# Set-up rearranged and the table of stage times refitted in a pipelined four-layer attention stack

## What was changed

Three things change.

1. The search for line ends. Its constants (`tri`, the new `tri_low`, `ident`, `position`) are made first, with a signal of their own (`search_made`). The lengths are laid twice side by side, so that the running sums stand on all 128 partitions; the upper 64 compare with positions 0 to 31, the lower 64 with 32 to 63, in one pass of 32 instead of two. The last matrix product takes two matmuls. The conversion of the lengths moves ahead of the split of the biases on VectorE.
2. The order of the loads. The ternary weights are issued before the biases are written back; the plugs of tiles 0 and 1 are loaded ahead of the `soon` weights, those of tile 2 ahead of the `later` weights.
3. The tables. All stage times, and with them the order on each engine where it differs, and the PSUM banks are replaced; `PERIOD` stays 489.

The core of the diff (of the tables, a few lines):

```diff
 PERIOD = 489
 PE_TIMES = """
-    l0a_kv 695, l0a_yt 695, l0a_q 702, l0a_sc 785, l0a_pt 836, l0a_pv 851, l0a_ot 875, l0a_out 889, l0f0_yt 950,
+    l0a_kv 711, l0a_yt 780, l0a_q 834, l0a_sc 855, l0a_pt 907, l0a_pv 914, l0a_ot 931, l0a_out 940, l0f0_yt 1016,
...
-    l3a_tt 2735, l3a_ot 2752, l3a_out 2768, l3f_qt 2835, l3f_hid 2867, l3g_qt 2953, l3g_out 2970
+    l3a_tt 2791, l3a_ot 2852, l3a_out 2863, l3f_qt 2896, l3f_hid 2941, l3g_qt 3022, l3g_out 3029
...
 PICK_TIMES = """
-    pick_reach 551, picks 1247
+    pick_reach 442, picks 1563
...
 SP_TIMES = """
-    l0a_dup 733, l0f0_dup 1019, l0f1_dup 1760, second 2219, first 2250, third 2411, store 3003
+    l0a_dup 0, l0f0_dup 459, l0f1_dup 642, second 1295, first 1299, third 1525, store 2202
...
 PREP_TIMES = """
-    turn0 791, turn1 901, ends 1010, scaled0 1089, scaled1 1135, scaled2 1241,
+    turn0 867, turn1 975, ends 1104, scaled0 1192, scaled1 1263, scaled2 1326,
...
 BANK_TABLE = """
-l0a_yt 5 1 l0a_ht
+l0a_yt 7 1 l0a_ht
-l0a_q 0 1 l0a_qs
+l0a_q 4 1 l0a_qs
...
             load_first(0)
             load_weights(now, "weights_now")
+            sp.dma_start(raw, d["tern"]).then_inc(signal("tern_in"), 16)
             sp.wait_ge(signal("bias_split"), 1)
...
             sp.dma_start(rows[0:4, :], mask_dram.rearrange("(m w) -> m w", m=4)).then_inc(signal("rows_in"), 16)
-            sp.dma_start(raw, d["tern"]).then_inc(signal("tern_in"), 16)
-            load_first(1)
-            load_weights(soon, "weights_soon")
             sp.wait_ge(signal("plug_made"), 1)
             sp.dma_start(plug_dram, plug_all[:]).then_inc(signal("plug_kept"), 16)
+            load_first(1)
+            sp.wait_ge(signal("plug_kept"), 16)
+            load_plug(0)
+            load_plug(1)
+            load_weights(soon, "weights_soon")
             load_first(2)
+            load_plug(2)
             load_weights(later, "weights_later")
             for i in range(3, G):
                 load_first(i)
-            sp.wait_ge(signal("plug_kept"), 16)
-            for i in range(G):
                 load_plug(i)
...
+            gp.drain().then_inc(signal("search_made"), 1)
...
+            dve.wait_ge(signal("lens_in"), 16)
+            v.tensor_copy(lens[:, 0:B], lens_i[:])
+            v.tensor_copy(lens[:, B:2 * B], lens_i[:]).then_inc(signal("lens_f"), 1)
             dve.wait_ge(signal("bias_in"), 48)
...
             dve.wait_ge(signal("cum"), 1)
-            dve.wait_ge(signal("consts"), 1)
-            ts(last[:], ps_all[0:B, 0, 0:ROW], -1.0, None, ALU.add)
+            dve.wait_ge(signal("search_made"), 1)
+            ts(last[:], ps_all[:, 0, 0:ROW], -1.0, None, ALU.add)
...
-            hit = wide_c[0:B, 0:2, :].rearrange("p g w -> p (g w)")[:, 0:ROW * 32].rearrange("p (l j) -> p l j", l=32)
-            for half in range(2):
-                lines = slice(32 * half, 32 * half + 32)
-                v.drain()
-                tt(hit, bc(last[:], 1, 32), bc(position[:, lines], 2, ROW), ALU.is_equal)
-                v.drain()
-                n = v.tensor_reduce(bound[:, lines], hit, AX.X, ALU.max)
-            n.then_inc(signal("bound"), 1)
+
+            hit = wide_c[:, 0:2, :].rearrange("p g w -> p (g w)")[:, 0:ROW * 32].rearrange("p (l j) -> p l j", l=32)
+            tt(hit, bc(last[:], 1, 32), bc(position[:], 2, ROW), ALU.is_equal)
+            v.drain()
+            v.tensor_reduce(bound[:], hit, AX.X, ALU.max).then_inc(signal("bound"), 1)
...
-            pe.wait_ge(signal("lens_f"), 1)
-            mm(ps_all[0:B, 0, 0:ROW], lens[:], tri[:], start=True, stop=True).then_inc(signal("cum"), 1)
-            pe.wait_ge(signal("bound"), 1)
-            mm(ps_all[0:ROW, 0, 0:B], bound[:], ident[0:B, 0:B], start=True, stop=True).then_inc(signal("bound_tp"), 1)
-            pe.wait_ge(signal("bound_ts"), 1)
-            mm(ps_all[0:B, 0, 0:ROW], bound_t[:], tri[:], start=True, stop=True).then_inc(signal("plug_p"), 1)
```

More of the change, by code:

```diff
@@ L49 @@
-    l2a_yt 2214, l2a_sc 2215, l2a_pt 2252, l2a_pv 2260, l2f_qt 2335, l2f_hid 2356, l2g_qt 2421, l2g_out 2437,
-    l3a_yt 2493, l3a_qkv 2493, l3a0_sc 2510, l3a1_sc 2627, l3a0_pt 2658, l3a0_pv 2683, l3a1_pt 2704, l3a1_pv 2727,
-    l3a_tt 2735, l3a_ot 2752, l3a_out 2768, l3f_qt 2835, l3f_hid 2867, l3g_qt 2953, l3g_out 2970
+    l0a_kv 711, l0a_yt 780, l0a_q 834, l0a_sc 855, l0a_pt 907, l0a_pv 914, l0a_ot 931, l0a_out 940, l0f0_yt 1016,
+    l0f0_qk 1030, l0f0_v 1149, l0f0_qkt 1163, l0f0_sc 1163, l0f0_pt 1243, l0f0_pv 1303, l0f0_ot 1359, l0f0_wo 1379,
@@ new lines @@
+    l0f0_sh 1401, l0f0_lt 1465, l0f0_hid 1495, l0f0_out 1548, l0f1_yt 1573, l0f1_qk 1609, l0f1_v 1629,
+    l0f1_qkt 1720, l0f1_sc 1819, l0f1_pt 1860, l0f1_pv 1879, l0f1_ot 1889, l0f1_wo 1897, l0f1_sh 1917, l0f1_lt 1977,
+    l0f1_hid 1995, l0f1_out 2035, l1a_yt 2058, l1a_out 2065, l1f_yt 2102, l1f_lg 2102, l1f_ot 2188, l1f_out 2196,
+    l2a_yt 2247, l2a_sc 2268, l2a_pt 2321, l2a_pv 2344, l2f_qt 2399, l2f_hid 2431, l2g_qt 2494, l2g_out 2520,
+    l3a_yt 2539, l3a_qkv 2545, l3a0_sc 2564, l3a1_sc 2658, l3a0_pt 2693, l3a0_pv 2706, l3a1_pt 2712, l3a1_pv 2760,
@@ L58 @@
-    l2f_round 2333, l2f_qts 2358, l2f_bent 2369, l2g_round 2391, l2g_qts 2431, l3a_ht 2484, l3a_q 2484, l3a_vs 2497,
-    l3a0_exp 2606, l3a0_pts 2650, l3a1_exp 2663, l3a0_os 2687, l3a1_pts 2698, l3a1_os 2709, l3a_ots 2759,
-    l3f_round 2825, l3f_qts 2856, l3f_bent 2870, l3g_round 2962, l3g_qts 2962
+    l0a_vs 772, l0a_ht 836, l0a_exp 869, l0a_pts 900, l0a_ots 937, l0f0_hs 997, l0f0_sq 1042, l0f0_vs 1171,
+    l0f0_qts 1182, l0f0_exp 1215, l0f0_pts 1283, l0f0_ots 1339, l0f0_lts 1450, l0f0_bent 1492, l0f1_hs 1575,
@@ new lines @@
+    l0f1_sq 1615, l0f1_vs 1681, l0f1_qts 1772, l0f1_exp 1821, l0f1_pts 1831, l0f1_ots 1889, l0f1_lts 1953,
+    l0f1_bent 1986, l1a_ht 2056, l1f_ht 2074, l1f_tanh 2174, l1f_ots 2186, l2a_ht 2293, l2a_exp 2307, l2a_pts 2310,
+    l2f_round 2384, l2f_qts 2409, l2f_bent 2438, l2g_round 2458, l2g_qts 2476, l3a_ht 2514, l3a_q 2541, l3a_vs 2552,
+    l3a0_exp 2673, l3a0_pts 2734, l3a1_exp 2750, l3a0_os 2750, l3a1_pts 2783, l3a1_os 2793, l3a_ots 2837,
+    l3f_round 2890, l3f_qts 2908, l3f_bent 2947, l3g_round 2982, l3g_qts 2999
@@ L61 @@
     """
 PATCH_TIMES = """
-    patch_sq 0, patch_power 1162
+    patch_sq 499, patch_power 1260
     """
 DVE_TIMES = """
[L66 to L79, removed]
+    l0a_st 652, l0a_var 667, l0a_eps 673, l0a_y 812, l0a_k 818, l0a_qs 838, l0a_max 868, l0a_sub 872, l0a_inv 947,
@@ new lines @@
+    l0a_o 953, l0a_x 973, l0f_st 976, l0f_var 990, l0f_eps 996, l0f_y 1000, l0f0_den 1105, l0f0_turned 1115,
+    l0f0_qkn 1193, l0f0_max 1264, l0f0_sub 1286, l0f0_inv 1327, l0f0_o 1327, l0f0_y1 1385, l0f0_st 1405,
+    l0f0_var 1425, l0f0_eps 1447, l0f0_y 1461, l0f0_gated 1526, l0f0_x 1571, l0f1_den 1695, l0f1_turned 1709,
+    l0f1_qkn 1778, l0f1_max 1817, l0f1_sub 1839, l0f1_inv 1885, l0f1_o 1885, l0f1_y1 1943, l0f1_st 1951,
+    l0f1_var 1951, l0f1_eps 1954, l0f1_y 1962, l0f1_gated 2039, l0f1_x 2054, l1a_st 2054, l1a_var 2054,
@@ new lines @@
+    l1a_eps 2068, l1a_y 2088, l1a_x 2106, l1f_st 2126, l1f_var 2127, l1f_eps 2139, l1f_lgs 2175, l1f_top 2196,
+    l1f_mid 2202, l1f_rest 2218, l1f_sel 2218, l1f_w 2235, l1f_o 2248, l1f_x 2271, l2a_st 2278, l2a_var 2278,
+    l2a_eps 2278, l2a_y 2278, l2a_max 2303, l2a_sub 2305, l2a_inv 2345, l2a_o 2362, l2a_x 2362, l2f_st 2362,
+    l2f_var 2362, l2f_eps 2362, l2f_y 2362, l2f_abs 2377, l2f_lim 2411, l2f_inv 2419, l2f_step 2431, l2f_pre 2446,
+    l2g_abs 2471, l2g_lim 2473, l2g_inv 2480, l2g_step 2480, l2g_x 2539, l3a_st 2539, l3a_var 2540, l3a_eps 2543,
@@ L80 @@
+    l3a_y 2550, l3a_part 2583, l3a0_max 2627, l3a0_sub 2644, l3a1_max 2752, l3a1_sub 2760, l3a_inv 2796, l3a_o 2821,
+    l3a_x 2865, l3f_st 2865, l3f_var 2869, l3f_eps 2883, l3f_y 2883, l3f_abs 2908, l3f_lim 2910, l3f_inv 2917,
+    l3f_step 2917, l3f_q 2923, l3f_act 2970, l3g_abs 2970, l3g_lim 2970, l3g_inv 3000, l3g_step 3024, l3f_x 3082
     """
 POOL_TIMES = """
-    l0a_rstd 537, l0a_part 584, l0f_rstd 920, l0f0n_rstd 999, l0f0_rot 1005, l0f0_one 1019, l0f0_rstd 1215,
-    l0f1n_rstd 1534, l0f1_rot 1538, l0f1_one 1560, l0f1_rstd 1890, l1a_rstd 1960, l1f_rstd 1995, l2a_rstd 2040,
@@ L84 @@
-    l2f_rstd 2261, l2f_xb 2263, l3a_rstd 2425, l3f_rstd 2650
+    l0a_rstd 574, l0a_part 698, l0f_rstd 924, l0f0n_rstd 1015, l0f0_rot 1023, l0f0_one 1058, l0f0_rstd 1339,
+    l0f1n_rstd 1568, l0f1_rot 1568, l0f1_one 1601, l0f1_rstd 1868, l1a_rstd 1961, l1f_rstd 2032, l2a_rstd 2140,
+    l2f_rstd 2239, l2f_xb 2385, l3a_rstd 2435, l3f_rstd 2787
     """
 PICK_TIMES = """
-    pick_reach 551, picks 1247
+    pick_reach 442, picks 1563
     """
 SP_TIMES = """
-    l0a_dup 733, l0f0_dup 1019, l0f1_dup 1760, second 2219, first 2250, third 2411, store 3003
+    l0a_dup 0, l0f0_dup 459, l0f1_dup 642, second 1295, first 1299, third 1525, store 2202
@@ L91 @@
     """
 PREP_TIMES = """
-    turn0 791, turn1 901, ends 1010, scaled0 1089, scaled1 1135, scaled2 1241,
```

(139 more changed lines are left out.)

## The computation

```python
# ln: layernorm over the features
x = x + tanh(g_xattn[0]) * L0_xattn(ctx, ln(x), masks)  # 8 heads of 16
x = x + tanh(g_ffn[0]) * L0_ffn(ln(x))     # 2 layers of local attention, 8 heads of 64, rotary, GLU
x = x + tanh(g_xattn[1]) * L1_xattn(ln(x), ctx, lens)  # depooling, below
x = x + tanh(g_ffn[1]) * L1_ffn(ln(x))     # 8 experts of rank 16, top 2
x = x + tanh(g_xattn[2]) * L2_xattn(ctx, ln(x), mask)  # 8 heads of 16
x = x + tanh(g_ffn[2]) * L2_ffn(ln(x))     # ternary weights, 8-bit activations
x = x + tanh(g_xattn[3]) * L3_xattn(ln(x), ctx)  # 16 heads of 8
x = x + tanh(g_ffn[3]) * L3_ffn(ln(x))     # ternary weights and a convolution of 3 taps
```

```python
bidx = jnp.cumsum(patch_lens, axis=1) - 1
boundary_mask = boundary_mask.at[jnp.arange(bsz)[:, None], bidx].set(1)
plug = jnp.clip(jnp.cumsum(boundary_mask, axis=1) - 1, 0, plen - 1)
```

## The kernel as it stood

| | before |
|---|---|
| median of three runs | 1769.86 us (1769.22 to 1777.59) |
| profiled execution: time | 1784.65 us |
| profiled execution: span | 1782.9 us |
| TensorE matmul busy | 1443.3 us, 81% |
| VectorE busy | 1366.3 us, 77% |
| ScalarE busy | 980.0 us, 55% |
| GpSimd busy | 733.6 us, 41% |
| mean granted TensorE clock | 0.928 |
| TensorE busy in 0 to 50 us | 9.23 us |
| DMA share in 0 to 50 us | 0.56, at 180 GB/s |

### Profiler output for the unedited kernel

The page is one execution under the profiler, slowest core; times in us unless marked ns, Lnnn a source line. Parts: engine busy times, 40 slices in busy tenths (PEclk is TensorE's granted clock), DMA queues, the critical chain, the costliest instruction groups (busy, mean ns, idle before and its releaser), DMA issues.

```text
span 1782.9 us, 41970 instructions
## 1 busy us (share of the span) xinstructions
PE 1443.3 (81%) x16268; PEld 1022.2 (57%) x16268; DVE 1366.3 (77%) x4055; ACT 980.0 (55%) x1992; POOL 733.6 (41%) x1140
## 2 busy tenths in 40 slices
PE   1567888888888888888888888888888888987775
PEld 1345565566665655666655556666566656665432
DVE  4466687887888888888887888888888888887652
ACT  0234555665566666566555655665665565565432
POOL 3244454334445544334444544334544544333200
PEclk9888799998999999999999999999999999999866
DMA  6001101111111101111111101111111111111000
GB/s 202 4 8 26 35 22 39 36 40 40 28 40 40 35 23 39 36 40 41 29 39 40 34 24 36 40 40 40 29 40 40 32 26 37 29 31 30 21 29 3
DMA packets 130947, 64.34 MB, mean 36 GB/s; under 512 B 97591, under 2 KB 123575, under 8 KB 130494
## 3 DMA queue, kind: packets, MB, share of 16 engines
q1 hardware_dynamic: 130750, 61.66, 13.2%
HBM read 50.05 MB, written 2.14 MB: 29 GB/s over the span
## 4 chain that ended last, share of the span: by engine, by line
PE 43%; DVE 30%; ACT 16%; issue 9%; POOL 1%; POOLq 0%; DVEq 0%; DMA 0%; SPq 0%; ACTq 0%
PE ps_all L1322 9%; DVE mx L1005 4%; PE ps_all L1315 4%; PE ps_all L1440 3%; PE ps_all L1356 3%; ACT wide_b L777 3%; DVE wide_b L1008 2%; ACT L696 2%; PE ps_all L1344 2%; PE ps_all L1426 2%; DVE den L1053 2%; DVE wide_b L1062 2%; PE ps_all L1395 2%; DVE wide_a L1059 2%; DVE small L1032 2%
## 5 line engine op out<-in xcount | busy, mean ns | idle before, releaser
L504 POOL TENSOR_TENSOR rstd<-rstd,minus_half 128x1 f32<-128x1 f32 x320 | 174.9, 550 | 944.3 <-DVE rstd L983 944.2
L1005 DVE TENSOR_REDUCE mx<-ps_all 128x8 f32<-128x1024 f32 (+1 forms) x192 | 165.9, 864 | 152.8 <-PE ps_all L1344 134.3
L504 POOL TENSOR_TENSOR rden<-rden,minus_half 128x16 f32<-128x16 f32 x64 | 188.0, 2937 | 9.7 <-issue 0.4
L504 POOL TENSOR_TENSOR wide_a<-wide_a,wide_b 128x256 f32<-128x256 f32 x256 | 177.5, 724 | 6.4 <-DVE wide_b L1062 6.4
L1322 PE MATMUL ps_all<-ident,wide_b 128*128 128x128 f32 x1024 | 170.6, 308 | 8.1 <-ACT wide_b L746 6.9
L733 ACT COPY wide_a<-ps_all 128x512 f32<-128x512 f32 (+1 forms) x192 | 136.6, 728 | 38.2 <-PE ps_all L1322 26.9
L1322 PEld LDWEIGHTS ps_all<-ident,wide_b 128*128 128x128 f32 x1024 | 143.9, 165 | 12.0 <-ACT wide_b L746 10.2
L733 ACT COPY wide_c<-ps_all 128x512 f32<-128x512 f32 (+1 forms) x96 | 69.9, 728 | 128.1 <-PE ps_all L1322 128.1
L696 ACT ACT_TABLE_LOAD x70 | 89.8, 1283 | 75.2 <-DVE wide_a L1202 47.1
L1382 PE MATMUL ps_all<-w_qkv,ht_shift 128*128 128x512 f32 x256 | 127.4, 622 | 2.2 <-ACT ht_shift L756 2.2
L1008 DVE TENSOR_TENSOR wide_b<-ps_all,mx 128x512 f32<-128x512 f32 (+1 forms) x160 | 125.8, 786 | 1.4
(11 more groups left out here) (262 smaller groups left out, 3776.7 us busy)
## 6 DMA issues: line engine op xcount, KB each, us to landing
wide_a<-in_k SPq DMA_DIRECT2D x64, 256.0 KB, 3.1
wide_c<-wide_c SPq DMA_DIRECT2D x128, 64.0 KB, 2.3
v_pad<-in_v SPq DMA_DIRECT2D x32, 256.0 KB, 3.9
v_pair<-in_v SPq DMA_DIRECT2D x32, 136.0 KB, 2.7
ctx_t<-in_ctx_t SPq DMA_DIRECT2D x32, 128.0 KB, 2.2
ctx_s<-in_ctx SPq DMA_DIRECT2D x32, 128.0 KB, 3.2
xin<-in_x SPq DMA_DIRECT2D x32, 64.0 KB, 2.2
mask_row<-in_mask_f SPq DMA_DIRECT2D x32, 64.0 KB, 2.8
```

The source lines that it names most:

```text
L504: return gp.tensor_tensor(o, a, b, op)
L1005: v.tensor_reduce(most, of, AX.X, ALU.max).then_inc(*done(f"{n}_max"))
```

## Timing with the edit

New time over old: 0.9872, so faster.

| | before | after |
|---|---|---|
| median | 1773.62 us (1769.22 to 1777.59, 4 runs) | 1752.07 us (1746.17 to 1760.33, 4 runs) |
| ratio to before | | 0.9872, 95% interval 0.9835 to 0.9909 |
| profiled execution: time, span | 1784.65, 1782.9 us | 1760.33, 1758.6 us |
| TensorE busy, mean granted clock | 1443.3 us (81%), 0.928 | 1474.8 us (84%), 0.911 |
| VectorE busy | 1366.3 us (77%) | 1367.9 us (78%) |

The kernel is 1.3% faster, 1752.07 us against 1758 predicted. The median of before has one run more than the table ahead of the prediction.

A forecast was written before the change was run, and what follows sets the result against it. The kernel was taken as one in-order pipeline: a start, 31 periods of 49.1 us a tile and a tail. From 1769.9 us, 12 for the start and 0 for the tables came off, giving 1758 us, range 1735 to 1774.

The forecast's parts named there:

- The tables, put at 0 us: Order on all engines over 31 periods: nominal 48.9 us against 49.1 measured, same work per tile, so 0 us gained.
- spread of half a microsecond a tile to either side: Uncertainty given to the new stage times and banks: the period could move half a microsecond a tile either way.
- The lead of the start: Set-up: tile 0's first score maximum at about 32 us instead of 44.48, 12 us kept by every later tile.
- the wait for the layer weights ending last: VectorE before tile 0's maximum: turn tables need weights there by 31.09 us, now issued about 4 us later.
- The stated way to the slower side: New stage and bank order makes an engine's head wait: 0.8 us a tile, 25 us in all, 1783 us; slower 0.16.
- The sum: Whole kernel: 1769.9 us less 12 for the start and 0 for the tables, 1758 us.

## Afterwards

### Why the prediction was right in its range and wrong in its sum

**The main cause.** The shorter period made the gain, and the new tables of stage times and PSUM banks made the shorter period. With the new tables on the old set-up the kernel took 1755.35 us, 0.9906 of before (0.9867 to 0.9945), at 48.02 us a tile (all stores, first to last); with the new set-up on the old tables it took 1771.49 us, 1.0003 of before (0.9968 to 1.0037), at 49.00 us a tile against 49.11. The whole change measured 0.9872 (0.9835 to 0.9909), 1752.07 us, at 48.40 us a tile. What shortened the period was idle time on TensorE: 7.1 us a tile before, 5.1 after, in the stretch from 500 to 1500 us.

**The tables, put at 0 us.** This term was mis-sized: it is (49.11 - 48.40) x 31 = 22 us in the profiled executions. The argument for 0 was that the nominal period stayed 489, read as 48.9 us, and that 49.1 was measured, so the schedule seemed to have nothing left. The nominal number only sets the order; the engines then run as fast as that order lets them, and with the new order the mean, 48.40, came below it. The 49.1 also hid what was left, since the last tiles leave closer together: in the stretch from 500 to 1500 us the stores before the change stood 50.1 us apart, and TensorE was idle 7.1 us of that. The list of what TensorE waited for in 500 to 1500 us begins so before the change (us in total, times, longest):

```profile
PE ps_all L1315 <- DVE vtmp L1177: 26.7, 20, 1.4
PE ps_all L1402 <- ACT wide_a L733: 23.9, 20, 1.2
PE ps_all L1322 <- ACT wide_c L739: 23.0, 19, 1.2
PE ps_all L1500 <- ACT ht L733: 18.9, 20, 0.9
PE ps_all L1388 <- DVE wide_b L1008: 14.6, 20, 0.7
```

and after it:

```profile
PE ps_all L1412 <- DVE wide_b L1070: 26.4, 19, 1.5
PE ps_all L1575 <- DVE wide_a L1227: 26.3, 20, 1.3
PE ps_all L1523 <- ACT ht L743: 7.5, 21, 0.4
```

Before, five waits of 0.7 to 1.3 us stand in nearly every tile; after, two do. The whole lists come to 136 us over 20.0 tiles and 103 over 20.2, which is 6.8 and 5.1 us a tile and matches the idle time (7.1 and 5.1). A few microseconds a tile of idle time on the busiest engine, spread over named waits, are what another order can win a part of; the prediction left this step out. Its spread of half a microsecond a tile to either side had no row behind it, and the measured 0.7 (0.6 in the stretch) lay outside.

**The clock took back about 1.3 us of those 1.9 a tile.** The mean granted clock in that stretch went from 0.97 to 0.94 and TensorE's busy time per tile from 43.0 to 44.3 us for the same matmuls. The two traces with the old tables agree in this, and so do the three with all the new ones (0.94 to 0.95). The mean is made of short falls from the full to the half level, 16 before and 22 after in that stretch, for some 68 and 116 us together. They come at certain places of a tile: the 160 wide matmuls with `w_qkv` of one line kept their median (593 and 592 ns), while their mean went from 593 ns to 716, and the 480 with `w_1` stayed at 276 and 275. With the order of the DMA queue alone put back the clock was 0.98, busy time 42.6 and idle time 6.1 us a tile, and the kernel as fast (1747.44 us). So less idle time was not all gain here, and the net is what counts. Which part of the tables places the waits so that the clock falls was not settled.

**The lead of the start, put at 12 us at tile 0's first maximum and held to be kept by every later tile.** The first half was near: 10.3 us, with the wait for the layer weights ending last as forecast (6.42 us on VectorE). The maximum came at 34.2 us where 32 was forecast; the weights had only been seen to be there by 31.1 us, and with the 4 us by which their issue moved that allowed up to 35. The second half failed. With the set-up alone, 10.2 us at the maximum were 5.7 us at tile 0's first norm sum and 2.6 us at its store. The first 4.5 us went because the lead ran into the next wait in line: TensorE waited 5.28 us for two copies that SyncE's queue issued at 41.4 and 42.1 us, behind a list of loads that was reordered but no shorter (41.0 and 41.7 before), and in which SyncE now stood 4.9 us for the written-back biases and the constants instead of 2.2. With those copies alone moved ahead of the last loads in the changed kernel, the matmul that used them started at 39.93 us instead of 44.23 and the first store left at 248.7 us instead of 254.5. The prediction had followed the path to the maximum and not one stage beyond. The Trainium skill, in "DMA: Bandwidth & Descriptors", section "Anatomy of one DMA — SWDGE (gpsimd) path", says that any wait on a semaphore happens on the issuing sequencer before dispatch. The section is on DMAs that GpSimd issues; if the same holds for SyncE, whose queue these copies use, the place in its order decides, and the moved copies agree with that.

**The rest of the lead went into the clock of the ramp.** In 50 to 100 us it was 0.67 with the set-up alone and 0.86 before, and the twenty matmuls of tile 0 with `w_o` and `w_1` took 4.85 us instead of 2.74. In both kernels it fell from the full to the half level (2.4 to 1.2 GHz) during a wait of TensorE of over 8 us; it returned about 14 us after the fall before and about 31 us after it with the new set-up. The Trainium skill, in "TensorE: Matmul & The Clock Gate", Part 1, says that the clock has these two levels and that activity releases the throttle. The fall agrees with it; why the return came so much later is not explained by it. That the clock is what cost the rest of the lead was read from the traces and not tested by a run of its own.

**The stated way to the slower side.** It was that a new order could put a wait at an engine's head, 0.8 us a tile. That did not happen with the full set of tables, but it is real and was sized too small: with the banks of before under the new order the kernel took 1941.65 us, with the orders of before for GpSimd, the DMA queue and ScalarE's two patch stages 1902.0 us, over 4 us a tile above before in each. With the banks this was idle time on TensorE, as forecast (12.5 us a tile against 5.1); with the side orders it was 8.2 us idle and 46.7 busy at a clock of 0.90, against 5.1 and 44.3 at 0.94 in the changed kernel.

**The sum.** 1758 us came near 1752 by luck. The start, put at 12 us, gave 2.6 us at the first store when alone and nothing that its runs resolve; the tables, put at 0, gave 18 us as the difference of medians when alone. These two misses went opposite ways and cancelled in part: the gain was 21.6 us where 12 were forecast. The rest of the nearness is the fourth run of the kernel before, which moved its median from 1769.9 to 1773.6 us.

### What to carry to other kernels

In a pipeline whose engines run a fixed order, turn the wait list of the busiest engine into microseconds per tile before calling the order neutral: it is the most that a reordering can win there, times the number of tiles, while an earlier start counts once. Read the clock with it, since part of what the waits give back can go to a lower clock. Follow an earlier start through every queue that the first tile passes, not only to the first wait that it removes; a queue whose list is rearranged but not shortened need not end any earlier. Change orders and buffer assignments that were made together as a set.
